# A block of four score heads at the head of a period, and the PSUM banks it takes

## The chip, the cores and the metric

The kernel runs on one core of one Trainium2 chip, as one launch. The metric is the device time of that launch in microseconds (us), the median of several runs. Five engines work side by side and meet through semaphores: TensorE (PE, its weight loads shown apart as PEld), VectorE (DVE), ScalarE (ACT), GpSimd (POOL) and SyncE (SP), which here issues every DMA. PSUM, where TensorE's results land, has eight banks of 512 fp32 columns.

## What is computed

Eight samples of 256 tokens by 256 features go through two layers. The first is an adapter whose weights are made per sample from a condition vector. The second is a transformer block with modulation: 16 attention heads of width 16, then an MLP of width 1024.

```python
# layer 0, per sample
down = relu(x @ (Wd + dWd).T + bd)
x = x + down @ (Wu + dWu).T + bu
# layer 1, per sample
h = layernorm(x) * g1 + b1
q, k, v = split(h @ W_qkv.T + b_qkv)            # 16 heads of 16
attn = softmax(q @ k.T / 4)
x = x + ((attn @ v) @ W_o.T + b_o) * a1
h = layernorm(x) * g2 + b2
x = x + (gelu_tanh(h @ W_f1.T + b_f1) @ W_f2.T + b_f2) * a2
```

## The kernel before

The whole work is unrolled in Python; each engine has one instruction list written out by hand, and the order in that list is the order of its queue. fp32 products are made of three fp32r products (high by high, high by low, low by high), so most matmuls come in threes from the helper `three` (L972).

A front part builds the per-sample adapter weights and projects q, k and v for all samples. Then the tensor engine's list runs a loop of periods, `for i in range(B)`, i = 0 to 7. Period i holds three samples at different stages:

- sample i has its attention. `score_pair(i, n)` (L1155) makes the transposed scores of heads n and n+1, each head in a bank of its own: four matmuls of 64 contraction rows, the two heads in the upper and lower half of the array. ACT takes the exponential of one head at a time (L655, `probs`), which frees the bank. `values(i, s, t)` (L1173) multiplies four heads' probabilities by v, with 32 columns of the array for each head;
- sample i+1 has its row maxima: `max_pair(i+1, n)` (L1131) makes two heads' scores once more, with 63 rows, in the banks `M_BANKS` = 3, 4, 5, and DVE reduces them (L792);
- sample c = i-2 ends its MLP (`mlp_out(c, 4..7)`, 128x128 matmuls of L972 on `wf` and `g`), and sample a = i-1 has its second layer norm's result transposed (`h2_transpose(a)`, L1012), turned into `h2T` by ACT (L498) and DVE (L777), and its MLP started (`mlp_in(a, ...)`).

Before, the score head n always stands in `S_BANKS[n % 3]`, banks 0, 1 and 2. So pair 2 (heads 2 and 3) takes banks 2 and 0 and needs the exponential of head 0, and pair 4 needs three exponentials. From i = 2 on, the tensor engine's list opens a period like this: pair 0; `mlp_out(c, 4)` (six matmuls); pair 2; `mlp_out(c, 5)` (six); `h2_transpose(a)` (four transposes); pair 4 with `max_pair(i+1, 0)`; `mlp_out(c, 6)` (six); pair 6 with `max_pair(i+1, 2)`; `values`. ACT's list is: exponentials of heads 0 to 3, `h2T_high(i-1)`, exponentials of heads 4 and on. `h2_transpose(a)` waits for `h2_ready`, the end of the layer norm: `rs` on POOL (L373), then `h` on DVE (L732). `mlp_out(c, 6)` waits for the last part of `g_lo` (DVE, L709).

Bank 4 (`M_BANKS[1]`) serves the row maxima of heads 1, 4, 7, 10 and 13 and, at the end of a period, the second quarter of `mlp_in`, which `gelu(c, 1)` reads; its count is in `gelu_done`.

Of the kernel before, what the change touches and what calls it, by code (L numbers as in the profile page):

```python
# [7 lines left out]
ACT = mybir.ActivationFunctionType  # L8
# [3 lines left out]
P = 256  # L12
# [3 lines left out]
NH, DH = 16, 16  # L16
# [45 lines left out]
S_BANKS = (0, 1, 2)  # L62
M_BANKS = (3, 4, 5)
# [5 lines left out]
def build(nc, x_tok, x_feat, cols_in, hbd_in, ident_in, base_in, small_w, wc_in, wqkv_in, wf1_in, wdelta_in,  # L69
          wf2_in, wo_in, rows_in, bcrow_in, out):  # L70
    ctx = ExitStack()
    with ctx:
# [3 lines left out]
        def at(name, shape, offset, dt=FP32):  # L76
            return nc.alloc_sbuf_tensor_at(name, shape, dt, offset=offset)
# [11 lines left out]
        def slot_at(i):  # L89
            return ring_at + i * CHUNK * 4  # L90
        q_stack = [at(f"q_stack{i}", [128, NE, G, P], slot_at(i), F32R) for i in range(2)]
        k_stack = [at(f"k_stack{i}", [128, NE, G, P], slot_at(2 + i), F32R) for i in range(2)]
        probs = [at(f"probs{i}", [128, PP, TT, P], slot_at(4 + i)) for i in range(2)]
# [72 lines left out]
        PS = ctx.enter_context(nc.psum_tensor("PS", [128, 8, 512], FP32))  # L166

        def bank(n):
            return PS[:, n, :]
# [58 lines left out]
        def down_bank(b):  # L228

            return B_Q if b == 1 else B_DN  # L230

        def f1_bank(c, m):

# [246 lines left out]
        def _(act):  # L480
# [164 lines left out]
            for i in range(B):  # L645
                for n in range(NH):
                    s, j = n // PP, n % PP
                    act.wait_ge(st_done, 8 * i + n // 2 + 1)
                    if i == 0 and n == 0:
                        act.wait_ge(down_done, B)  # L650
                    if i == 0 and n == PP:
                        act.wait_ge(qk_saved[0], 16 * (FRONTS // 2))
                    if s >= 2 and j == 0:
                        act.wait_ge(pv_done, SET * i + s - 1)
                    act.activation(probs[s % 2][:, j].rearrange("p t q -> p (t q)"), bank(S_BANKS[n % 3]), ACT.Exp,  # L655
                                   scale=DH ** -0.5).then_inc(exp_done, 1)
                    if i >= 1 and n == (5 if i == 1 else 3):
                        h2T_high(i - 1)
                    if n == 11:
                        copy_o(i, 0)  # L660
                    if i == 0 and n == 3:
                        act.wait_ge(h1tr_done, B)
                        act.wait_ge(v_done, B - 2)
                        high_of(h1T[1][0], (B_H1, B_DN), B - 1, M_G1, M_B1, 2).then_inc(h1T_hi, 1)
                    if i == 0 and n == 5:
                        k_high(B - 2, ACC)
                    if i == 0 and n >= 9 and n % 2 == 1:
                        weights_high(wf2, wf2_f, ld_wf2, (n - 9) // 2, 4)
                    if i == 0 and n == 13:
                        copy_v(B - 2, ACC)  # L670
                    if i == 1 and n == 3:
                        copy_v(B - 1, ACC)
                copy_o(i, 1)
                c = i - 1
                if i == 0:
                    copy_negmax(1)
                    oT_high(0)
                    q_high(B - 1, ACC)
                    k_high(B - 1, M_BANKS[1])
                else:  # L680
                    table(ACT.Gelu_apprx_tanh)
                    if i == 1:
                        act.wait_ge(w_lo, 3)
                    gelu(c, 0)
                    if i == 1:
                        act.wait_ge(qk_late_saved, 16 * 2)
                    if i == B - 1:
                        oT_high(i)
                    gelu_high(c, 0)
                    if i + 1 < B:  # L690
                        copy_negmax(i + 1)
                    gelu(c, 1)
                    if i + 1 < B:
                        oT_high(i)
                    gelu_high(c, 1)
                    for m in (2, 3):
                        gelu(c, m)
                        gelu_high(c, m)
                    if i + 1 < B:
                        table(ACT.Exp)  # L700
# [265 lines left out]
        def _(pe):  # L966
# [140 lines left out]
            def max_pair(b, n, banks=M_BANKS):  # L1107
                if n == 0:
                    pe.wait_ge(stacked[b % 2], 16 * 6 * (b // 2 + 1))
                    if b >= 3:  # L1110
                        pe.wait_ge(gelu_done, 4 * (b - 2))
                if b == 0 and n == 0:
                    pe.wait_ge(dve_cond, 4)
                if b == 0 and n >= 4 and banks[0] == M_BANKS[0]:

                    pe.wait_ge(sm_read, n if n - 2 not in (2, 8) else n - 2)
                if b >= 1 and n >= 2:
                    pe.wait_ge(sm_read, NH * b + n - 1)
                if n == 2 and b == 1:
                    pe.wait_ge(h1T_hi, B)  # L1120
                    pe.wait_ge(h1T_f_ready, B)
                if n == 0 and b == 2:
                    pe.wait_ge(k_lo, B)
                if n == 2 and b >= 2:
                    pe.wait_ge(h2T_hi, b - 1)
                    pe.wait_ge(h2T_f_ready, b - 1)
                for t in range(TT):
                    for r in range(RT):
                        g, e, _ = place(n + r)
                        row = r * ROWS  # L1130
                        m = pe.matmul(PS[:, banks[(n + r) % len(banks)], t * P:(t + 1) * P],  # L1131
                                      q_stack[b % 2][row:row + MROW, e, g, t * 128:(t + 1) * 128],
                                      k_stack[b % 2][row:row + MROW, e, g, :], start=True, stop=True)
                m.then_inc(sm_done, 1)
# [11 lines left out]
                    pe.matmul(PS[:, at_, 0:P], wqkv[0][:, 0, 0:128], wqkv[0][:, 0, 0:P], start=True, stop=True)  # L1146

            def score_pair(i, n):
                if n >= 2:
                    pe.wait_ge(exp_done, NH * i + n - 1)  # L1150
                for t in range(TT):
                    for r in range(RT):
                        g, e, _ = place(n + r)
                        row = r * ROWS
                        m = pe.matmul(PS[:, S_BANKS[(n + r) % 3], t * P:(t + 1) * P],  # L1155
                                      k_stack[i % 2][row:row + MROW + 1, e, g, t * 128:(t + 1) * 128],
                                      q_stack[i % 2][row:row + MROW + 1, e, g, :], start=True, stop=True)
                m.then_inc(st_done, 1)
# [157 lines left out]
            for n in range(NCHUNK // 2):  # L1316
# [4 lines left out]
                if n == 0:  # L1321
                    pe.wait_ge(ld_small, 16)
                    for f in range(KT):
                        m = pe.matmul(PS[:, 4, f * B:(f + 1) * B], wt1[:, f * 128:(f + 1) * 128], cond_t,
                                      start=True, stop=True)
# [55 lines left out]
            for i in range(B):  # L1381
# [3 lines left out]
                if i >= 1:  # L1385
                    pe.wait_ge(a1o_ready, i)
                for n in range(0, NH, RT):
                    score_pair(i, n)
                    if i == 1 and n in (2, 4):
                        keep_busy(M_BANKS[2], 6)  # L1390
                    if i == 1 and n == 4:
                        h2_transpose(a)
                    if i == 1 and n == 6:
                        pe.wait_ge(v_ready, B)
                        keep_busy(ACC, 8)
                    if n >= LAG and more:
                        max_pair(i + 1, n - LAG)
                    if n in (6, 10, 14):
                        values(i, (n - 6) // 4, 0)
                        values(i, (n - 6) // 4, 1)  # L1400
                    if c >= 0 and n in (0, 2, 4, 8):
                        mlp_out(c, (4, 5, 6, 6, 7)[n // 2])
                    if i == 0 and n == 0:
                        h1_transpose(B - 1)
                    if i == 0 and n in (2, 4):
                        if n == 2:
                            pe.wait_ge(q_lo, B - 1)
                        project_k(B - 2, ACC, (n // 4,))
                    if i == 0 and n in (10, 12):
                        if n == 10:  # L1410
                            pe.wait_ge(k_lo, B - 1)
                        project_v(B - 2, ACC, (n // 12,))
                    if i == 1 and n == 0:
                        project_v(B - 1, ACC, (1,))
                    if i >= 2 and n == 2:
                        h2_transpose(a)
                    if i == 1 and n in (8, 12):
                        if n == 8:
                            pe.wait_ge(v_ready, B)
                        mlp_in(a, 0, n // 12)  # L1420
                    if c >= 0 and n == 12:
                        pe.wait_ge(a2y_ready, c + 1)
                        mlp_in(a, 0, 0)
                        mlp_in(a, 0, 1)
# [117 lines left out]
```

## Time and profile before

| | |
|---|---|
| median of 3 runs | 332.83 us (332.78 to 332.97) |
| span of the profiled execution | 332.8 us |
| that execution's own time | 334.56 us |
| PE busy | 305.2 us, 92% |
| PEld busy | 237.1 us, 71% |
| DVE busy | 207.7 us, 62% |
| ACT busy | 207.2 us, 62% |
| POOL busy | 109.5 us, 33% |
| chain that ended last, by engine | PE 75%, DMA 11%, ACT 6%, DVE 3%, issue 2% |

The span runs from the first instruction to the last that the profile shows; the execution's own time holds 1.8 us around it. Starts are in us from the span's start. A matmul's duration has its pipeline in it, so matmuls overlap in the list and what one costs is read from start to start.

### The profile page before, as it was taken

What the parts mean: (1) busy time and instruction counts of PE and PEld (TensorE: products, weight loads), DVE (VectorE), ACT (ScalarE), POOL (GpSimd) and SP (SyncE); (2) the same over time, 40 slices, a digit from 0 to 9 for tenths busy, and PEclk for the clock granted to TensorE, in tenths of its full rate; (3) what the DMA queues carried; (4) which work ended last, traced back from release to release, by engine and by line L of the source; (5) the groups of instructions that cost most, each with busy time, mean ns of one, the idle gap of its engine ahead of it and who ended that gap; (6) DMA issues with size and microseconds to landing.
All of it is one profiled execution on the core that took longest, in us unless ns stands there. A gap on an engine that the chain in (4) does not pass through costs nothing.

```text
span 332.8 us, 6669 instructions
## 1 busy us (share of the span) xinstructions
PE 305.2 (92%) x2644; PEld 237.1 (71%) x2644; DVE 207.7 (62%) x420; ACT 207.2 (62%) x416; POOL 109.5 (33%) x100
## 2 busy tenths in 40 slices
PE   0589879979999899999999999999999999999996
PEld 0133228968889668779769769868877977967995
DVE  0022216856998876787686686787777697721852
ACT  0132104557675964778769759768777786886560
POOL 5000625565352540750440440431233233143220
PEclk9999999999999999999999999999999999999999
DMA  7999999949856236333053044024123211001000
GB/s 268 426 425 422 420 390 406 390 184 301 310 215 207 112 96 210 145 98 97 2 151 105 2 114 138 7 69 140 49 65 101 92 26 41 2 19 49 1 33 32
DMA packets 17743, 52.89 MB, mean 159 GB/s; under 512 B 2080, under 2 KB 4768, under 8 KB 14256
## 3 DMA queue, kind: packets, MB, share of 16 engines
q1 hardware_dynamic: 17712, 52.46, 43.5%
q8 instruction: 21, 0.34, 0.4%
q14 instruction: 10, 0.08, 0.1%
HBM read 41.82 MB, written 10.50 MB: 157 GB/s over the span
## 4 chain that ended last, share of the span: by engine, by line
PE 75%; DMA 11%; ACT 6%; DVE 3%; issue 2%; SPq 1%; POOL 1%; DVEq 0%; ACTq 0%; POOLq 0%
PE PS L972 38%; PE PS L1173 9%; PE PS L1155 7%; DMA ring<-wdelta_in 6%; PE PS L1131 5%; PE PS L1275 3%; DMA wqkv_f<-wqkv_in 3%; DMA base<-base_in 2%; PE PS L1005 2%; ACT h2T_hi L498 2%; PE PS L1183 2%; PE PS L998 2%; PE PS L987 1%; ACT probs L655 1%; PE PS L1012 1%
## 5 line engine op out<-in xcount | busy, mean ns | idle before, releaser
L792 DVE TENSOR_REDUCE negmax<-PS 128x2 f32<-128x512 f32 x128 | 82.3, 685 | 15.2 <-PE PS L1131 12.6
L655 ACT ACTIVATE probs<-PS 128x512 f32<-128x512 f32 x128 | 69.5, 598 | 29.4 <-PE PS L1155 28.6
L373 POOL TENSOR_TENSOR rs<-ve,neghalf 128x2 f32<-128x2 f32 x16 | 13.8, 864 | 90.4 <-DVE ve L723 90.0
L972 PE MATMUL PS<-wf_hi,g_hi 128*128 128x256 f32 x128 | 38.8, 303 | 0.0
L972 PE MATMUL PS<-h2T_hi,wf_hi 128*128 128x256 f32 x124 | 38.1, 308 | 0.0
L1275 PE MATMUL PS<-ring,hbd 128*32 128x512 f32 x128 | 26.0, 690 | 12.7 <-DMA base<-base_in 11.3
L972 PE MATMUL PS<-wf_lo,g_hi 128*128 128x256 f32 x128 | 36.2, 283 | 0.0
L972 PE MATMUL PS<-wf_hi,g_lo 128*128 128x256 f32 x128 | 36.1, 282 | 0.0
L972 PE MATMUL PS<-h2T_lo,wf_hi 128*128 128x256 f32 x124 | 34.9, 282 | 0.0
L972 PE MATMUL PS<-h2T_hi,wf_lo 128*128 128x256 f32 x124 | 34.9, 281 | 0.0
L1173 PE MATMUL PS<-probs,v_all 128*32 128x256 f32 x512 | 34.3, 385 | 0.2 <-ACT probs L655 0.2
L1155 PE MATMUL PS<-q_stack,k_stack 64*128 64x256 f32 x256 | 32.1, 329 | 1.8 <-ACT probs L655 0.8
L1155 PEld LDWEIGHTS PS<-q_stack,k_stack 64*128 64x128 f32 x256 | 19.1, 184 | 15.3 <-ACT probs L655 10.1
L571 ACT ACTIVATE gelu_f<-PS,cols 128x256 f32<-128x256 f32 x64 | 26.4, 464 | 2.6 <-PE PS L1229 2.4
L1131 PE MATMUL PS<-k_stack,q_stack 63*128 63x256 f32 x256 | 27.6, 296 | 0.2
L709 DVE TENSOR_TENSOR g_lo<-gelu_f,g_hi 128x512 fp32r<-128x512 f32 x32 | 22.0, 687 | 8.7 <-ACT g_hi L580 8.7
L832 DVE SCALAR_TENSOR_TENSOR w_ad<-PS,base 128x512 f32<-128x512 f32 (+2 forms) x11 | 8.6, 815 | 29.5 <-PE PS L1284 26.3
L972 PEld LDWEIGHTS PS<-wf_hi,g_hi 128*128 128x128 f32 x128 | 24.3, 190 | 3.2
L1131 PEld LDWEIGHTS PS<-k_stack,q_stack 63*128 63x128 f32 x256 | 19.4, 186 | 8.5 <-DVE negmax L792 6.7
L972 PEld LDWEIGHTS PS<-h2T_hi,wf_hi 128*128 128x128 f32 x124 | 23.5, 190 | 2.6 <-DVE negmax L792 1.0
L972 PEld LDWEIGHTS PS<-wf_lo,g_hi 128*128 128x128 f32 x128 | 24.5, 191 | 0.0
L972 PEld LDWEIGHTS PS<-wf_hi,g_lo 128*128 128x128 f32 x128 | 24.5, 191 | 0.0
(140 smaller groups left out, 669.1 us busy)
## 6 DMA issues: line engine op xcount, KB each, us to landing
ring<-wdelta_in SPq DMA_DIRECT2D x15, 1024.0 KB, 17.1
qk_scr<-qk_parts SPq DMA_DIRECT2D x7, 1024.0 KB, 6.1
q_stack<-qk_scr SPq DMA_DIRECT2D x24, 256.0 KB, 3.3
k_stack<-qk_scr SPq DMA_DIRECT2D x24, 256.0 KB, 3.5
wf_f<-wf_in SPq DMA_DIRECT2D x2, 1024.0 KB, 13.1
a<-a_scr SPq DMA_DIRECT2D x8, 256.0 KB, 3.3
out<-X SPq DMA_DIRECT2D x7, 256.0 KB, 2.6
ring<-wdelta_in SPq DMA_DIRECT2D x2, 512.0 KB, 20.1
```

The costliest lines, as they stand in the source:

```text
L373: pool.tensor_tensor(rs[:, :], ve[:, :], neghalf[:, :], ALU.pow).then_inc(rs_ready, 1)
L498: last = act.activation(out_[:, f, :], PS[:, banks[f], 0:P], ACT.Identity, scale=mod[:, g + f, b:b + 1], bias=mod[:, beta + f, b:b + 1])
L571: last = act.activation(gelu_f[:, f, :], PS[:, f1_bank(c, m), f % 2 * P:(f % 2 + 1) * P], ACT.Gelu_apprx_tanh, bias=column(C_BF1 + f))
L655: act.activation(probs[s % 2][:, j].rearrange("p t q -> p (t q)"), bank(S_BANKS[n % 3]), ACT.Exp, scale=DH ** -0.5).then_inc(exp_done, 1)
L709: return dve.tensor_tensor(lo, x, hi.bitcast(FP32), ALU.subtract)
L792: dve.tensor_reduce(negmax[:, :, r * NE * G + e * G + g], bank2(banks[n % len(banks)]), AX.X, ALU.max, negate=True).then_inc(sm_read, 1)
L832: dve.scalar_tensor_tensor(w_ad[:, b0:b1, c0:c0 + nc_].rearrange("p b c -> p c b"), at_.rearrange("p (c b) -> p c b", b=B)[:, :, b0:b1], D ...
L972: m = pe.matmul(out_, lhs[a], rhs[c], start=first and i == 0 and a == c == 0, stop=last and i == n - 1 and a == 1, **kw)
L1131: m = pe.matmul(PS[:, banks[(n + r) % len(banks)], t * P:(t + 1) * P], q_stack[b % 2][row:row + MROW, e, g, t * 128:(t + 1) * 128], k_stac ...
L1155: m = pe.matmul(PS[:, S_BANKS[(n + r) % 3], t * P:(t + 1) * P], k_stack[i % 2][row:row + MROW + 1, e, g, t * 128:(t + 1) * 128], q_stack[i ...
L1173: m = pe.matmul(PS[32 * j:32 * j + 32, VAL, s % 2 * P:(s % 2 + 1) * P], v_all[:, i, t, c:c + 32], probs[s % 2][:, j, t, :], start=t == 0, ...
L1275: m = pe.matmul(PS[to:to + 32, b2 % 2, :], hbd[:, k, :], data[:, k, j, :], start=k == 0, stop=k == KH - 1)
```

## The change

Only periods i = 2 to 7 change. Heads 0 to 3 get four banks of their own: 0, 1, 2 and bank 4, the fourth head's, which belongs to the row maxima. Head n from 4 on takes `S_BANKS[(n - 1) % 3]`, one place on. Pair 2 moves to directly behind pair 0, ahead of `mlp_out(c, 4)`, and waits for all gelus of sample i-2 instead of the exponential of head 0. Pair 4 waits for two exponentials in place of three. `max_pair(i+1, 0)`, which writes banks 3 and 4, gets one wait more, for four exponentials of the period. The waits of pairs 6 to 14 keep their numbers. No matmul, activation or DMA is added or removed, and no other list than the tensor engine's changes its order.

```diff
+        def s_bank(i, n):
+
+            if i < 2 or n < 3:
+                return S_BANKS[n % 3]
+            return M_BANKS[1] if n == 3 else S_BANKS[(n - 1) % 3]
@@
-                    act.activation(probs[s % 2][:, j].rearrange("p t q -> p (t q)"), bank(S_BANKS[n % 3]), ACT.Exp,
+                    act.activation(probs[s % 2][:, j].rearrange("p t q -> p (t q)"), bank(s_bank(i, n)), ACT.Exp,
@@ max_pair
                     if b >= 3:
                         pe.wait_ge(gelu_done, 4 * (b - 2))
+
+                        pe.wait_ge(exp_done, NH * (b - 1) + 4)
@@ score_pair
-                if n >= 2:
+                if i >= 2 and n == 2:
+                    pe.wait_ge(gelu_done, 4 * (i - 1))
+                elif i >= 2 and n == 4:
+                    pe.wait_ge(exp_done, NH * i + 2)
+                elif n >= 2:
                     pe.wait_ge(exp_done, NH * i + n - 1)
@@
-                        m = pe.matmul(PS[:, S_BANKS[(n + r) % 3], t * P:(t + 1) * P],
+                        m = pe.matmul(PS[:, s_bank(i, n + r), t * P:(t + 1) * P],
@@ the loop of the periods
                 for n in range(0, NH, RT):
-                    score_pair(i, n)
+                    if i < 2 or n != 2:
+                        score_pair(i, n)
+                    if i >= 2 and n == 0:
+                        score_pair(i, 2)
```

## Rows read from the trace of the kernel before

**Rows 1.** The page, part 1: busy time of each engine, share, instructions.
```profile
PE 305.2 (92%) x2644; PEld 237.1 (71%) x2644; DVE 207.7 (62%) x420; ACT 207.2 (62%) x416; POOL 109.5 (33%) x100
```

**Rows 2.** Busy time by stretch, two whole periods: stretch, length, each engine, clock, DMA, GB/s.
```profile
157.78:184.09 26.31, 26.05 (x256) 21.25 (x255) 19.66 (x38) 20.18 (x39) 7.61 (x7) 1.00 0.27 82
...
262.96:289.27 26.31, 26.06 (x255) 21.25 (x254) 19.66 (x38) 20.18 (x39) 7.61 (x7) 1.00 0.08 22
```

**Rows 3.** Waits in period 3 (184.0 to 210.3): who waited, total, times, longest.
```profile
PEld PS L1155 <- ACT probs L655: 1.3, 4, 0.4
...
PEld PS L1131 <- DVE negmax L792: 0.8, 2, 0.4
```

**Rows 4.** The chain that ended last, in period 3: start, length, what.
```profile
187.32 0.56 ACT h2T_hi L498
...
188.46 0.50 ACT probs L655
...
189.00 0.51 PE PS L1155 x4
```

**Rows 5.** Timeline, PE, opening of period 3: start, length, engine, line, count, idle before.
```profile
184.09 0.50 PE L1155 MATMUL PS<-q_stack,k_stack 64*128 64x256 f32 x4
...
184.52 0.39 PE L972 MATMUL PS<-wf_hi,g_hi 128*128 128x256 f32 x1
...
184.74 0.28 PE L972 MATMUL PS<-wf_lo,g_hi 128*128 128x256 f32 x1
...
184.86 0.28 PE L972 MATMUL PS<-wf_hi,g_lo 128*128 128x256 f32 x1
...
185.22 0.28 PE L972 MATMUL PS<-wf_hi,g_lo 128*128 128x256 f32 x1
...
185.43 0.50 PE L1155 MATMUL PS<-q_stack,k_stack 64*128 64x256 f32 x4
...
185.86 0.39 PE L972 MATMUL PS<-wf_hi,g_hi 128*128 128x256 f32 x1
...
186.08 0.28 PE L972 MATMUL PS<-wf_lo,g_hi 128*128 128x256 f32 x1
...
186.68 0.60 PE L1012 MATMUL PS<-ident,h 128*128 128x128 f32 x4
...
187.21 0.50 PE L1155 MATMUL PS<-q_stack,k_stack 64*128 64x256 f32 x4
```

**Rows 6.** Timeline, the other engines in the same stretch.
```profile
184.63 1.09 ACT L655 ACTIVATE probs<-PS 128x512 f32<-128x512 f32 x2 [1.26 <-PE PS L1155]
...
185.20 0.74 DVE L732 TENSOR_SCALAR h<-X,mv,rs 128x256 f32<-128x256 f32 x2 [0.59 <-POOL rs L373]
...
185.97 1.09 ACT L655 ACTIVATE probs<-PS 128x512 f32<-128x512 f32 x2 [0.25 <-PE PS L1155]
...
186.58 0.46 PEld L1012 LDWEIGHTS PS<-ident,h 128*128 128x128 f32 x4
...
187.32 1.15 ACT L498 ACTIVATE h2T_hi<-PS,mod 128x256 fp32r<-128x256 f32 x2 [0.26 <-PE PS L1012]
...
188.36 2.27 ACT L655 ACTIVATE probs<-PS 128x512 f32<-128x512 f32 x4
```

**Rows 7.** Timeline, a score pair with a max pair behind it, twice.
```profile
187.43 0.31 PEld L1131 LDWEIGHTS PS<-k_stack,q_stack 63*128 63x128 f32 x4
...
187.55 0.40 PE L1131 MATMUL PS<-k_stack,q_stack 63*128 63x256 f32 x4
...
187.88 0.39 PE L972 MATMUL PS<-wf_hi,g_hi 128*128 128x256 f32 x1
...
188.57 0.28 PE L972 MATMUL PS<-wf_hi,g_lo 128*128 128x256 f32 x1
...
192.24 0.51 PE L1155 MATMUL PS<-q_stack,k_stack 64*128 64x256 f32 x4
...
192.79 1.08 ACT L655 ACTIVATE probs<-PS 128x512 f32<-128x512 f32 x2 [0.49 <-PE PS L1155]
...
192.91 1.07 PE L1173 MATMUL PS<-probs,v_all 128*32 128x256 f32 x16
```

## The prediction

> **What bounds the kernel now.** I read the page's busy times first: the tensor engine is busy 92% of the span, and no other engine passes 71% [rows 1]. Then busy time by stretch, cut at the starts of the first score pair of each period: the periods from 2 on are 26.3 us long, all alike, with PE busy 26.05 us at a granted clock of 1.00 [rows 2]. Two of the six rows stand there. So a period is a full TensorE queue, and what shortens it is work that queue no longer does or gaps it no longer has. The list of waits of one period shows what holds the queue: only exponentials (1.3 us of weight-load idleness in 4 places) and row maxima (0.8 us in 2), and no DMA [rows 3]. Most of that idleness is no loss, as a weight load is idle while matmuls still run; the chain says where it is real.
>
> The chain of period 3 leaves PE once near the change: from the transposes of h2 to the two ACT instructions for h2T (start 187.32), to the exponential of head 4 (188.46), and back to PE with score pair 6 at 189.00 [rows 4]. Had PE not waited there, pair 6 would have followed the last matmul of mlp_out(c, 6), started at 188.57 [rows 7], after the 0.21 us that a change from these matmuls to scores takes (185.22 to 185.43 [rows 5]), so at 188.78. The wait costs 0.22 us a period. It hangs on the transposes, which PE itself does, so if they start earlier by some amount, pair 6 does too.
>
> **What the second pair costs where it stands.** All in rows 5, start to start. Matmuls of the MLP follow each other every 0.12 us (184.74 to 184.86). From the last of mlp_out(c, 4) at 185.22 to the second of mlp_out(c, 5) at 186.08 is 0.86 us. Without pair 2 between, it would be two steps, 0.24 us. So pair 2 there costs 0.86 - 0.24 = 0.62 us: 0.21 into the pair, 0.43 for it (185.43 to 185.86), and 0.10 more for the first matmul behind it (0.22 to its follower, not 0.12).
>
> **What it costs behind pair 0.** No row shows two score pairs in a row. The nearest is a score pair with a max pair behind it, also four matmuls on half the array's rows: from 187.21 [rows 5] to the next MLP matmul at 187.88 [rows 7] is 0.67 us. Pair 0 alone, to the next MLP matmul, is 0.43 us (184.09 to 184.52 [rows 5]). So a second pair adds 0.24 us. The same 0.67 stands at the pairs started at 192.24, whose `values` follow at 192.91 [rows 7]. I take 0.24. The other bound is that pair 2 costs as much as a pair alone, 0.43. Below 0.24 I see nothing: that is two steps of 0.12, the pace at which 256 columns go through.
>
> The Trainium skill, in "TensorEngine Tiling (Array Packing)", section Tiling Modes, says that a change of tiling mode drains the engine. This trace agrees: 0.21 and 0.10 us beyond pace are seen on the two sides of each lone pair [rows 5].
>
> **Sum.** 0.62 - 0.24 = 0.38 us a period; with the other bound, 0.62 - 0.43 = 0.19 us. Six periods change: 6 x 0.38 = 2.28 us, or 6 x 0.19 = 1.14 us.
>
> **Does all of it reach the end?** I set up the new opening of period 3 with pair 0 still at 184.09. The block's first MLP matmul starts at 184.09 + 0.67 = 184.76; twelve MLP matmuls and the step behind them take 0.22 + 11 x 0.12 = 1.54 us; transposes at 186.30, where they were at 186.68 [rows 5]; pair 4 at 186.83 and max pair 0 at 187.17, with the old distances. Four things could hold this up.
>
> The layer norm: h ends at 185.20 + 0.74 = 185.94, and the transposes' weight load, now at 186.58 [rows 6], would be at 186.20. 0.26 us are left. That chain starts from the output projection in the period before, which keeps its distance to pair 0.
>
> ACT: the exponentials of heads 0 and 1 start at 184.63, 0.54 us after their pair. Those of heads 2 and 3 start at 185.97 after an idle 0.25 us [rows 6]; this idleness goes, as their pair ends by 184.9. Four in a row take 2.27 us (the row at 188.36 [rows 6]), so ACT is free at 184.63 + 2.27 = 186.90. h2T_hi starts 0.64 us behind the transposes (186.68 to 187.32), so at 186.94. The two meet within 0.04 us: ACT allows at most 187.32 - 186.90 = 0.42 us a period, just over what PE gives. What is late next is ACT's row of exponentials, and a further cut on PE here would bring nothing.
>
> Pair 4: it needs two exponentials, done by 185.72 (184.63 + 1.09). It doesn't wait. It doesn't now either: three are done by 187.06 and it starts at 187.21, after its transposes.
>
> The added wait: max pair 0 needs four exponentials, 186.90. Its weight load runs 0.12 us ahead of its matmul (187.43 to 187.55 [rows 7]), so at 187.05. 0.15 us are left. Behind the waiting instruction stand mlp_out(c, 6), pair 6, its max pair and `values`; DVE waits for the maxima. But even if the exponentials were no earlier than now, 185.97 + 1.09 = 187.06 [rows 6], that is 0.01 us late, and the 0.22 us at pair 6 lie behind it as cover. I cost it at nothing; as instructions, waits already satisfied, the changed waits of pairs 2 and 4 too. The gelus that pair 2 waits for stand on ACT's list ahead of the first exponential and of 1.26 us in which ACT waits [rows 6].
>
> From the transposes on nothing changes its distance: h2T, exponential 4, pair 6, all pairs behind, `values`. DVE's h2T_f and row maxima and POOL's h2T_lo start from the same transposes. SP's list is not touched; its loads are called from the scores' and maxima's ends and move with them. Period 7 has no max pairs but opens alike, so it gives the same.
>
> So the whole 0.38 us should pass, six times. Span 332.8 - 2.3 = 330.5 us. That execution took 334.56 us, 1.8 us more than its span, while the runs' median of 332.83 us is close to the span itself; I take the difference off the median: 332.83 - 2.28 = 330.55 us, call it 330.5 (0.7% faster).
>
> **Rivals.**
>
> *A pair in the block costs as much as one alone.* Then PE saves 0.19 us a period: 331.7 us. For it: the block reads other weights with the same half of the array as the pair before. Against it: the max pair's weight loads start at 187.43, while the score pair's matmuls run from 187.21 to 187.71 [rows 5, 7]. "TensorE: Matmul & The Clock Gate" of the Trainium skill, in Part 3, says that a weight load overlaps matmuls in flight only where the row group differs. By that rule the block's second pair would load only as the first one's matmuls end, which gives this rival's time; the trace speaks against it by the row at 187.43. Chance 0.12.
>
> *The gain is hidden: ACT's exponentials bind.* If the block held back the first exponential, or four in a row with a matmul in the neighbouring bank went slower than at 188.36, then h2T and pair 6 come as late as before. From a delay of 0.04 us on it eats the gain one for one, and at 0.42 us (first exponential at 185.05) nothing is left: 332.8 us. A delay by one extra pair, 0.24 us, leaves 0.18 us a period: 331.75 us. Against it: at 192.79 an exponential starts 0.55 us after its pair's start at 192.24, ahead of the block's end at 192.91 [rows 7], so signals come out of the middle of such a block. Chance of no measurable change: 0.08; of a part lost: inside the range, 0.07.
>
> *Slower.* The same place, further: the signal of pair 0 reaches ACT only when the array has drained for the next mode, so at the block's end plus a pair's lag, 184.09 + 0.67 + 0.54 = 185.30. Then four exponentials end at 187.57, h2T starts 0.25 us later than now, and max pair 0 with all behind it waits for head 3 too. The price is 6 x 0.25 = 1.5 us: 334.3 us. It decides from a first exponential later than 185.05. The row at 192.79 speaks against it. Chance 0.05.
>
> *It gives more.* PE's pace says no; ACT's 0.42 us a period is the cap unless the exponentials themselves run closer: 332.83 - 2.52 = 330.3 us. Chance 0.03.
>
> **The numbers.** Forecast as summed 0.65, the four rivals 0.12 + 0.15 + 0.05 + 0.03. The range goes from below the cap, 330.1, to past the dear pair and the partly bound ACT, 331.9; outside are no change and slower. About 0.2% (0.7 us) is what a measurement of this kernel can tell from no change, so faster means below 332.16 us: 0.65 + 0.12 + 0.07 + 0.03 = 0.87. Within 0.2%: 0.08. Slower: 0.05.
>
> **What the changed kernel's profile would show.** Pair 0 and pair 2 merged as eight score matmuls, the next MLP matmul 0.67 us after the first (right) or 0.86 us (first rival). Four exponentials in one row of 2.27 us, 0.54 us behind pair 0, with no 0.25 us gap. h2T_hi 2.3 us after the first exponential, not 2.69. Pair 4 0.53 us behind the transposes, its max pair 0.34 us behind it with no idleness from `probs`. Pair 6 still waits for an exponential. Periods of 25.9 us in place of 26.3. The prediction is wrong if the opening shrinks by 0.38 us and the period does not, for then some engine holds a clock of its own that I took to follow PE.

## The result, and the profile after

The changed kernel takes 330.75 us (330.56 to 330.94, 4 runs) where the kernel before takes 332.87 us (332.78 to 332.97, 4 runs). The ratio is 0.9934, with a 95% interval of 0.9918 to 0.995: faster by 2.1 us, against 2.28 us forecast. A second comparison on one chip, told below, gives 2.25 us.

Busy time by stretch of the changed kernel, two stretches as long as a period, each cut 0.21 us behind the start of a pair 0: stretch, length, then each engine's busy time and instructions, clock, DMA share, GB/s. They answer to [rows 2].

```profile
156.67:182.59 25.92, 25.68 (x256) 21.14 (x256) 19.66 (x38) 20.07 (x39) 7.60 (x8) 1.00 0.25 83
...
260.33:286.25 25.92, 25.68 (x256) 21.14 (x256) 19.67 (x38) 20.07 (x39) 7.61 (x8) 1.00 0.07 22
```

A period is 25.92 us where it was 26.3 us, and TensorE's busy time falls by 0.37 us at the same number of matmuls. So the time came out of TensorE's own list, not out of a pause in it.

The opening of period 3, timeline of the changed kernel, TensorE with two of its weight loads (L1167 is the score line, L978 the MLP's, L1018 the transposes', L1139 the row maxima's). It answers to [rows 5, 7].

```profile
182.38 0.74 PE L1167 MATMUL PS<-q_stack,k_stack 64*128 64x256 f32 x8
183.05 0.19 PEld L978 LDWEIGHTS PS<-wf_hi,g_hi 128*128 128x128 f32 x1
183.05 0.39 PE L978 MATMUL PS<-wf_hi,g_hi 128*128 128x256 f32 x1
183.15 0.19 PEld L978 LDWEIGHTS PS<-wf_lo,g_hi 128*128 128x128 f32 x1
183.27 0.28 PE L978 MATMUL PS<-wf_lo,g_hi 128*128 128x256 f32 x1
...
184.59 0.60 PE L1018 MATMUL PS<-ident,h 128*128 128x128 f32 x4
185.12 0.30 PEld L1167 LDWEIGHTS PS<-q_stack,k_stack 64*128 64x128 f32 x4 [0.17 <-ACT probs L661]
185.12 0.50 PE L1167 MATMUL PS<-q_stack,k_stack 64*128 64x256 f32 x4
...
185.46 0.40 PE L1139 MATMUL PS<-k_stack,q_stack 63*128 63x256 f32 x4
185.79 0.39 PE L978 MATMUL PS<-wf_hi,g_hi 128*128 128x256 f32 x1
...
186.91 0.51 PE L1167 MATMUL PS<-q_stack,k_stack 64*128 64x256 f32 x4
```

The two pairs are one block of eight matmuls, and the next MLP matmul starts 0.67 us behind its start. From pair 0 to pair 4 it is 2.74 us (182.38 to 185.12) where it was 3.12 us (184.09 to 187.21 [rows 5]): 0.38 us. Pair 4 still follows its transposes by 0.53 us, the max pair follows pair 4 by 0.33 to 0.34 us, pair 6 follows the transposes by 2.32 us as before. The idleness at 185.12 is the weight load's, while transposes still run; the same 0.17 us stood there before.

The other engines in that stretch, same view. They answer to [rows 6].

```profile
182.93 2.07 ACT L661 ACTIVATE probs<-PS 128x512 f32<-128x512 f32 x4 [1.25 <-PE PS L1167]
...
183.49 0.74 DVE L738 TENSOR_SCALAR h<-X,mv,rs 128x256 f32<-128x256 f32 x2 [0.59 <-POOL rs L379]
...
184.49 0.46 PEld L1018 LDWEIGHTS PS<-ident,h 128*128 128x128 f32 x4
...
185.23 1.15 ACT L504 ACTIVATE h2T_hi<-PS,mod 128x256 fp32r<-128x256 f32 x2 [0.23 <-PE PS L1018]
...
186.27 2.28 ACT L661 ACTIVATE probs<-PS 128x512 f32<-128x512 f32 x4
```

The four exponentials run without a gap, and take 2.07 us, not 2.27 us. ACT then idles 0.23 us until the transposes are there; the forecast left it 0.04 us. h ends at 184.23, 0.26 us ahead of the transposes' weight load, as worked out.

The six openings are alike. From pair 0 of period 2 to the span's end it was 332.8 - 157.8 = 175.0 us (start of the first period in [rows 2]); now it is 172.7 us, from the row below to a span of 329.2 us. The difference is 2.3 us. The rest of the 3.6 us between the two spans (332.8 and 329.2 us) lies ahead of that row, where the two kernels have the same instructions; it isn't the change's.

```profile
156.46 0.74 PE L1167 MATMUL PS<-q_stack,k_stack 64*128 64x256 f32 x8
```

### The profile page after: what moved, and what is told of

The parts are those of the page before. It is cut to its first block, busy times and chain, and to the rows that moved or that the text cites. A ratio compares the mean times of both kernels' runs of the same rounds, so it can differ in the third digit from the quotient of the medians.

```text
span 329.2 us, 6669 instructions
## 1 busy us (share of the span) xinstructions
PE 302.7 (92%) x2644; PEld 235.9 (72%) x2644; DVE 207.6 (63%) x420; ACT 206.6 (63%) x416; POOL 109.4 (33%) x100
## 4 chain that ended last, share of the span: by engine, by line
PE 75%; DMA 11%; ACT 6%; DVE 3%; issue 2%; SPq 1%; POOL 1%; DVEq 0%; ACTq 0%; POOLq 0%
PE PS L978 38%; PE PS L1185 9%; PE PS L1167 7%; DMA ring<-wdelta_in 6%; PE PS L1139 5%; PE PS L1287 3%; DMA wqkv_f<-wqkv_in 3%; PE PS L1011 2%; DMA base<-base_in 2%; ACT h2T_hi L504 2%; PE PS L1195 2%; PE PS L1004 2%; PE PS L993 1%; ACT probs L661 1%; PE PS L1018 1%
## 5 line engine op out<-in xcount | busy, mean ns | idle before, releaser
L978 PE MATMUL PS<-h2T_hi,wf_hi 128*128 128x256 f32 x124 | 38.2, 308 | 0.0
L978 PE MATMUL PS<-wf_hi,g_hi 128*128 128x256 f32 x128 | 38.2, 298 | 0.0
L978 PE MATMUL PS<-wf_lo,g_hi 128*128 128x256 f32 x128 | 36.2, 283 | 0.0
L978 PE MATMUL PS<-wf_hi,g_lo 128*128 128x256 f32 x128 | 36.1, 282 | 0.0
L978 PE MATMUL PS<-h2T_lo,wf_hi 128*128 128x256 f32 x124 | 34.9, 282 | 0.0
L978 PE MATMUL PS<-h2T_hi,wf_lo 128*128 128x256 f32 x124 | 34.9, 282 | 0.0
L1167 PE MATMUL PS<-q_stack,k_stack 64*128 64x256 f32 x256 | 30.5, 324 | 1.9 <-ACT probs L661 1.0
L1167 PEld LDWEIGHTS PS<-q_stack,k_stack 64*128 64x128 f32 x256 | 18.7, 185 | 14.5 <-ACT probs L661 10.1
L1139 PE MATMUL PS<-k_stack,q_stack 63*128 63x256 f32 x256 | 27.6, 296 | 0.2
L978 PEld LDWEIGHTS PS<-wf_hi,g_hi 128*128 128x128 f32 x128 | 24.4, 191 | 2.4
L1139 PEld LDWEIGHTS PS<-k_stack,q_stack 63*128 63x128 f32 x256 | 19.4, 186 | 8.5 <-DVE negmax L798 6.7
L978 PEld LDWEIGHTS PS<-h2T_hi,wf_hi 128*128 128x128 f32 x124 | 23.5, 190 | 2.6 <-DVE negmax L798 1.0
L978 PEld LDWEIGHTS PS<-wf_lo,g_hi 128*128 128x128 f32 x128 | 24.5, 191 | 0.0
L978 PEld LDWEIGHTS PS<-wf_hi,g_lo 128*128 128x128 f32 x128 | 24.5, 191 | 0.0
```

What stands on the lines that cost most here:

```text
L978: m = pe.matmul(out_, lhs[a], rhs[c], start=first and i == 0 and a == c == 0, stop=last and i == n - 1 and a == 1, **kw)
L1167: m = pe.matmul(PS[:, s_bank(i, n + r), t * P:(t + 1) * P], k_stack[i % 2][row:row + MROW + 1, e, g, t * 128:(t + 1) * 128], q_stack[i % 2 ...
```

## The experiments

The theory: the gain is the price of a change between half-array and full-array matmuls, paid around each lone pair and once for a block, and it passes whole because all that follows hangs on the transposes. The rivals: looser waits bring it; order alone brings it; a pair costs the same anywhere. Two more questions were how much room ACT has, and whether the 0.22 us gap ahead of pair 6 can be filled. Where a run's row is shown, starts are compared within that run.

### Order undone, banks and waits kept

```diff
-                    if i < 2 or n != 2:
-                        score_pair(i, n)
-                    if i >= 2 and n == 0:
-                        score_pair(i, 2)
+                    score_pair(i, n)
```

> The changed kernel with only the order undone: pair 2 stands between mlp_out(c, 4) and mlp_out(c, 5) again, the four banks and all changed waits stay. Theory (the gain is in what surrounds pair 2 on TensorE): the opening from pair 0 to pair 4 is 3.12 us again, the period 26.3 us, the time 332.8 to 332.9 us, all of the gain gone. Rival (the looser waits and the fourth bank bring the gain): the time stays at 330.7 us.

333.06 us, ratio to before 1.0001 (0.9989 to 1.0012). In this kernel's trace pair 4 starts 3.12 us behind pair 0 again (182.78 to 185.90). The chain has h2T in two successive periods 26.30 us apart:

```profile
186.01 0.57 ACT h2T_hi L504
...
212.31 0.57 ACT h2T_hi L504
```

The fourth bank and the looser waits alone give nothing. The whole gain is in the place of pair 2.

### Order kept, the three old banks and waits

```diff
-            if i < 2 or n < 3:
-                return S_BANKS[n % 3]
-            return M_BANKS[1] if n == 3 else S_BANKS[(n - 1) % 3]
+            return S_BANKS[n % 3]
...
-                        pe.wait_ge(exp_done, NH * (b - 1) + 4)
...
-                if i >= 2 and n == 2:
-                    pe.wait_ge(gelu_done, 4 * (i - 1))
-                elif i >= 2 and n == 4:
-                    pe.wait_ge(exp_done, NH * i + 2)
-                elif n >= 2:
+                if n >= 2:
```

> The changed kernel's order with the old three banks and old waits: pair 2 directly behind pair 0, but it needs the first exponential. That ends 0.54 + 0.60 us after pair 0's start, so pair 2 would start at 1.18 us instead of some 0.45 and be followed after 0.43 by the MLP: the first MLP matmul 1.61 us behind pair 0's start against 0.67. Theory (the bank is there to let the block stand without a wait): 0.94 us a period lost against the changed kernel, 6 x 0.94 = 5.6 us, 336.4 us, slower than before. Rival (order alone is enough, the wait is covered): 330.7 us.

336.53 us, ratio 1.0106 (1.0092 to 1.012). Timeline of this kernel, TensorE:

```profile
183.10 0.50 PE L1159 MATMUL PS<-q_stack,k_stack 64*128 64x256 f32 x4
184.30 0.50 PE L1159 MATMUL PS<-q_stack,k_stack 64*128 64x256 f32 x4 [0.69 <-ACT probs L659]
184.73 0.39 PE L976 MATMUL PS<-wf_hi,g_hi 128*128 128x256 f32 x1
```

Pair 2 waits for the first exponential and starts 1.20 us behind pair 0 (1.18 expected); the MLP follows at 1.63 us, against 0.67 us. 6 x 0.96 = 5.8 us lost against the changed kernel, 5.8 us measured (336.53 - 330.75, taken on two chips). So order needs the bank, and the bank is worth nothing without the order.

### One more pair, in the block and alone

The extra pair, `extra_pair`, has the operands of pair 2 and writes banks 3 and 5, unread; its definition is left out of the cuts below. In the first kernel it stands behind pair 2, in the second between `mlp_out(c, 4)` and `mlp_out(c, 5)`.

```diff
                     if i >= 2 and n == 0:
                         score_pair(i, 2)
+                        extra_pair(i)
```

> The changed kernel with one more score pair (four matmuls, results not used, banks 3 and 5) directly behind pair 2 in periods 2 to 7. It measures what one more pair costs inside a block. Theory (only the first pair of a block pays for the change of mode): 0.24 us a period, a block of twelve matmuls of 0.91 us to the next MLP matmul, 6 x 0.24 = 1.4 us, 332.2 us. Rival of the prediction (each pair costs as one alone): 0.43 us a period, 333.3 us.

```diff
                         mlp_out(c, (4, 5, 6, 6, 7)[n // 2])
+                        if n == 0:
+                            extra_pair(i)
```

> The changed kernel with the same extra pair put between mlp_out(c, 4) and mlp_out(c, 5), alone among MLP matmuls. Theory: 0.62 us a period, as read for pair 2 before the change, 6 x 0.62 = 3.7 us, 334.5 us. Rival (the place doesn't matter, a pair is a pair): the same as the extra pair in the block, 332.2 us.

In the block: 332.06 us, ratio to before 0.9969 (0.9957 to 0.9981), so 1.3 us above the changed kernel, 0.22 us a period. Alone: 334.53 us, ratio 1.0044 (1.0031 to 1.0057), 3.8 us above it, 0.63 us a period. The changed kernel was timed on another chip, so the traces are the better measure: from one pair 0 to the next it is 26.15 us with the pair in the block (182.34 to 208.49 in the chain) and 26.52 us with the pair alone (182.77 to 209.29), 0.23 and 0.60 us more than 25.92. Timeline of the first:

```profile
182.27 0.74 PE L1167 MATMUL PS<-q_stack,k_stack 64*128 64x256 f32 x8
182.85 0.40 PE L1177 MATMUL PS<-q_stack,k_stack 64*128 64x256 f32 x4
183.18 0.39 PE L978 MATMUL PS<-wf_hi,g_hi 128*128 128x256 f32 x1
```

and of the second:

```profile
184.07 0.28 PE L978 MATMUL PS<-wf_hi,g_lo 128*128 128x256 f32 x1
184.28 0.50 PE L1177 MATMUL PS<-q_stack,k_stack 64*128 64x256 f32 x4
184.71 0.38 PE L978 MATMUL PS<-wf_hi,g_hi 128*128 128x256 f32 x1
184.93 0.28 PE L978 MATMUL PS<-wf_lo,g_hi 128*128 128x256 f32 x1
```

Twelve matmuls in a block take 0.91 us to the MLP, eight took 0.67: the third pair adds 0.24 us. Alone, the same pair takes 0.86 us from MLP matmul to second MLP matmul, less two steps of 0.12, 0.62 us. This is the prediction's sum measured by itself: 0.62 - 0.24 = 0.38 us. The rival by which a pair costs 0.43 us also in a block is out.

### Four full-array matmuls in the same place

```diff
                         mlp_out(c, (4, 5, 6, 6, 7)[n // 2])
+                        if n == 0:
+                            keep_busy(M_BANKS[0], 4)
```

> The changed kernel with four more matmuls of the MLP's own shape (128 rows, 128x256, results not used) between mlp_out(c, 4) and mlp_out(c, 5): the place of the lone extra pair, and as many matmuls, but no change of mode. Theory (what a lone pair costs beyond 0.24 us is the change of mode): four steps of 0.12, 0.48 us a period, 6 x 0.48 = 2.9 us, 333.6 us, less than the 0.62 us of the lone half-array pair though each of these uses the whole array. Rival (interrupting the MLP's accumulation for another bank costs it): 0.62 us or more a period, 334.5 us or more.

333.58 us, ratio 1.0018 (1.0009 to 1.0027): 2.8 us above the changed kernel measured beside it (330.79 us), 0.47 us a period. Timeline of this kernel:

```profile
184.25 0.64 PE L1154 MATMUL PS<-wqkv_hi 128*128 128x256 f32 x4
184.73 0.28 PE L978 MATMUL PS<-wf_hi,g_hi 128*128 128x256 f32 x1
184.85 0.28 PE L978 MATMUL PS<-wf_lo,g_hi 128*128 128x256 f32 x1
```

Four steps of 0.12 us; the first MLP matmul behind takes 0.28 us and is followed after 0.12, where behind a score pair it takes 0.38 us and is followed after 0.22. Leaving the accumulation for another bank costs nothing, changing between half and full array does. What the change consists of stays open. Where it happens, the profile has the weight load start with its matmul, as at 183.05 in the changed kernel, and elsewhere 0.12 us ahead of it (183.15 and 183.27). Whether the 0.38 us is the array running empty, or weight loads that no longer run ahead, no run here separates. Four matmuls that use the whole array cost less (0.48 us) than four that use half of it and stand alone (0.62 us), and twice as much as those in a block (0.24 us), where four matmuls, two on each half, take the time of two steps.

### How much room ACT has

Small activations, results unused, behind the exponential of head 3 and ahead of `h2T_high`: one (128x1), three (128x20, the cut below) and six (128x10).

```diff
+                    if i >= 2 and n == 3:
+                        for k in range(3):
+                            act.activation(extra[:, i - 2, k], cols[:, 0:20], ACT.Exp)
                     if i >= 1 and n == (5 if i == 1 else 3):
                         h2T_high(i - 1)
```

> The changed kernel with one more small activation (128x1, 0.2 us in the profile) on ScalarE behind the exponential of head 3 in periods 2 to 7, ahead of h2T_high. It measures ACT's slack there. The prediction gave ACT 0.04 us of slack: then 0.16 us a period is lost, 6 x 0.16 = 1.0 us, 331.7 us. The changed kernel's trace shows ACT idle 0.23 us ahead of h2T_hi and the four exponentials in 2.07 us and not 2.27: then nothing is lost, 330.7 us.

> The changed kernel with three small activations (128x20, from a constant tile) on ScalarE behind the exponential of head 3 in periods 2 to 7, ahead of h2T_high. One small one (0.20 to 0.22 us) cost nothing. Theory (ACT's slack is 0.23 us a period): if the three add 0.6 us, h2T_hi starts 0.37 us later and the loss is 6 x 0.37 = 2.2 us, 333.0 us; in any case the period grows by what they add less 0.23 us. If they cost nothing, ACT isn't on this path at all.

> The changed kernel with six small activations on ScalarE behind the exponential of head 3, ahead of h2T_high. One took 0.22 us, three took 0.46 us and ran up to the start of h2T_hi without delaying it. So six take some 0.82 us, 0.36 us beyond the slack. Theory (the transposes, h2T, exponential 4 and pair 6 are a chain whose delay passes whole): 6 x 0.36 = 2.2 us lost against the changed kernel, 332.9 us, as slow as before the change. Rival (there is more cover, behind pair 6): 330.7 us.

One: 331.23 us (330.51 to 331.88), ratio to before 0.9939 (0.9925 to 0.9954), against the changed kernel's 0.9934. The prediction's 0.04 us of room would have made it 331.7 us; the median alone is between the two, so the trace has to decide. Timeline of ACT:

```profile
183.82 2.07 ACT L662 ACTIVATE probs<-PS 128x512 f32<-128x512 f32 x4 [1.26 <-PE PS L1171]
185.75 0.22 ACT L666 ACTIVATE extra<-scrap 128x1 f32<-128x1 f32 x1
186.12 1.15 ACT L505 ACTIVATE h2T_hi<-PS,mod 128x256 fp32r<-128x256 f32 x2
```

h2T_hi starts 2.30 us behind the first exponential, as in the changed kernel (182.93 to 185.23): nothing is lost. Its periods in the chain are 25.92 us too (157.42, 183.35, 209.26), and what this execution takes longer lies ahead of the first changed opening. Three: 330.7 us, ratio 0.9927 (0.9915 to 0.9939). They fill the room to the end:

```profile
182.54 2.07 ACT L662 ACTIVATE probs<-PS 128x512 f32<-128x512 f32 x4 [1.26 <-PE PS L1171]
184.46 0.46 ACT L666 ACTIVATE extra<-cols 128x20 f32<-128x20 f32 x3
184.84 1.15 ACT L505 ACTIVATE h2T_hi<-PS,mod 128x256 fp32r<-128x256 f32 x2
```

Six: 331.36 us, ratio 0.9949 (0.9936 to 0.9961), 0.6 us above the changed kernel beside it, where 2.2 us were expected.

```profile
182.62 2.07 ACT L662 ACTIVATE probs<-PS 128x512 f32<-128x512 f32 x4 [1.27 <-PE PS L1171]
184.55 0.73 ACT L666 ACTIVATE extra<-cols 128x10 f32<-128x10 f32 x6
185.15 1.04 ACT L505 ACTIVATE h2T_hi<-PS,mod 128x256 fp32r<-128x256 f32 x2
186.05 2.31 ACT L662 ACTIVATE probs<-PS 128x512 f32<-128x512 f32 x4
```

Two things were off. Six take 0.73 us, not 0.82. And h2T_hi starts 2.53 us behind the first exponential, 0.23 later than in the changed kernel, but the exponential behind it comes 3.43 us behind, only 0.09 later than there (182.93 to 186.27). h2T_hi is two instructions, of which the second waits on DVE's first half of the same work (`half_whole`); the pair took 1.04 us here and 1.15 us elsewhere. In the changed kernel both engines start at 185.23, and ACT's second instruction starts at 185.81, behind DVE's first half of 0.54 us. Here it is DVE that waits for ACT before its second half, so its first had ended at 185.46 (185.76 less 0.30), ahead of ACT's second start at 185.61:

```profile
185.76 0.54 DVE L787 TENSOR_SCALAR h2T_f<-PS,mod 128x256 f32<-128x256 f32 x1 [0.30 <-ACT h2T_hi L505]
```

So 0.1 us of the 1.15 is ACT's wait for DVE, and a late start swallows it. Pair 6 follows the first exponential by 4.10 us against 3.98 us (182.93 to 186.91), by this row of the six-activation kernel:

```profile
186.72 0.50 PE L1171 MATMUL PS<-q_stack,k_stack 64*128 64x256 f32 x4 [0.27 <-ACT probs L662]
```

So it is 0.12 us late, and 6 x 0.12 = 0.7 us is about what was lost. (From the openings at 156.04 to 286.20 its periods are 26.03 us, 0.11 us above 25.92.) So the chain does pass a delay on, but ACT has about 0.1 us more room than its idle row shows.

### Filling the gap ahead of pair 6

Three of the six matmuls of `mlp_out(c, 7)` are moved from behind pair 8 to behind `mlp_out(c, 6)`.

```diff
-                        mlp_out(c, (4, 5, 6, 6, 7)[n // 2])
+                        if n == 8:
+                            mlp_out(c, 7, (1,))
+                        else:
+                            mlp_out(c, (4, 5, 6)[n // 2])
+                        if n == 4:
+                            mlp_out(c, 7, (0,), False)
```

> The changed kernel with the first half of mlp_out(c, 7) (three matmuls, tile 0) moved from behind pair 8 to behind mlp_out(c, 6), ahead of pair 6, where TensorE waits for the exponential of head 4. Theory (0.22 us a period are a true gap on TensorE, the only one in the opening): 0.36 us of work moves in, pair 6 starts 0.14 us later than now, 0.22 us a period are gained, 6 x 0.22 = 1.3 us, 329.4 us. Rival (pair 6 later holds up ACT or the row maxima, whose rows run without a gap there): 330.7 us or, if the delay of 0.14 us is paid in full, up to 331.6 us.

330.45 us, ratio to before 0.9922 (0.991 to 0.9935): 0.3 us below the changed kernel, 0.4 us by the two ratios, where 1.3 were expected, and its periods are 25.9 us like the changed kernel's. The gap was filled, and up to pair 10 the gain is there. In the chain of the changed kernel the block and pair 10 of period 3 are these:

```profile
182.45 0.67 PE PS L1167 x8
...
190.23 0.43 PE PS L1167 x4
```

and in the chain of this one:

```profile
182.12 0.67 PE PS L1167 x8
...
189.68 0.44 PE PS L1167 x4
```

7.78 us against 7.56 us, the 0.22 us of the gap. Then it goes. Timeline of this kernel, TensorE:

```profile
189.61 0.51 PE L1167 MATMUL PS<-q_stack,k_stack 64*128 64x256 f32 x4
189.95 0.47 PE L1139 MATMUL PS<-k_stack,q_stack 63*128 63x256 f32 x4
190.35 1.07 PE L1185 MATMUL PS<-probs,v_all 128*32 128x256 f32 x16
191.35 0.50 PE L1167 MATMUL PS<-q_stack,k_stack 64*128 64x256 f32 x4
191.71 0.50 PE L1139 MATMUL PS<-k_stack,q_stack 63*128 63x256 f32 x4
```

A score pair with its max pair takes 0.74 us here at pair 10 (189.61 to 190.35) instead of 0.67, and the max pair behind pair 12 is drawn out to 0.50 us. DVE's rows of the same stretch show who is late:

```profile
189.17 1.29 DVE L798 TENSOR_REDUCE negmax<-PS 128x2 f32<-128x512 f32 x2 [0.38 <-PE PS L1139]
190.38 0.68 DVE L834 TENSOR_TENSOR a2y<-PS,a 128x512 f32<-128x512 f32 x1
190.97 2.57 DVE L798 TENSOR_REDUCE negmax<-PS 128x2 f32<-128x512 f32 x4
```

From 189.17 DVE has no pause, and a2y stands between the row maxima of heads 5 and 6 on its list, 0.68 us that the next max pairs wait for. The rival named in the expectation, the row maxima, holds. Moving a2y one row maximum on, with the moved matmuls kept, tests it:

```diff
-                    if n == 5 and i >= 2:
+                    if n == 6 and i >= 2:
                         mlp_scaled(i - 2)
```

> The changed kernel with three matmuls of mlp_out(c, 7) ahead of pair 6, as tried before, and DVE's a2y (0.68 us) moved one row maximum later, behind head 6 in place of head 5. In the run without the second edit 0.22 us were gained up to pair 10 and given back at the max pairs 6 and 8, held by the row maxima and a2y on DVE (0.07 and 0.12 us beyond a block's 0.67). Theory: the 0.12 us at max pair 8 go, 6 x 0.12 = 0.7 us below that run, 329.7 to 330.0 us. Rival (DVE's total bounds this stretch): no better than 330.45 us.

> The changed kernel again, unchanged, for a comparison on one chip: 330.7 us.

> The changed kernel with three matmuls of mlp_out(c, 7) ahead of pair 6 and a2y one row maximum later, again, beside the changed kernel on the same chip: 0.9 us below it, 329.8 us.

329.81 us, ratio to before 0.9898 (0.9886 to 0.9911). On the next chip, side by side: the changed kernel 330.79 us, ratio 0.9933 (0.992 to 0.9945), and this one 329.87 us, ratio 0.9903 (0.989 to 0.9917), with 333.04 us for the kernel before. So 0.9 us better than the changed kernel, and 3.2 us better than the one before. The chain of this second run has the openings of two successive periods 25.76 us apart:

```profile
182.12 0.67 PE PS L1167 x8
...
207.88 0.67 PE PS L1167 x8
```

That is 0.16 us below 25.92; of the 0.22 us gap, 0.06 stay with DVE at pair 10, which with its max pair still takes 0.74 us in this trace. The move of a2y alone, without the moved matmuls, wasn't run; in the changed kernel pair 10 with its max pair takes 0.67 us (190.16 to 190.83), so nothing is held there that it could free.

## Why the prediction was right, and where it wasn't

**What bounds.** Right. Periods are a full TensorE queue, and 0.38 us taken out of it shorten the period by 0.38 us.

**Pair 2 where it stood, 0.62 us.** Right, and measured by itself: 0.62 us from start to start, 0.60 to 0.63 us a period. The sentence that finds "0.21 and 0.10 us beyond pace" around a lone pair misreads one figure: 0.21 us is the whole step into the pair, of which 0.12 is the pace and 0.09 the extra. The 0.38 us are 0.09 on the way in, 0.19 for the pair itself (0.43 against 0.24) and 0.10 behind it; the sum isn't touched.

**Pair 2 in the block, 0.24 us.** Right. It was read from a neighbour, a score pair with a max pair behind it. The block of eight has the same 0.67 us, and a third pair adds 0.24 us again. The upper bound of 0.43 us, which the first rival took, was not met. Nor was the rule of the Trainium skill ("TensorE: Matmul & The Clock Gate", Part 3), by which a weight load overlaps matmuls in flight only where the row group differs: this trace doesn't agree with it. The row at 187.43, which the prediction holds against the rule, leaves a way out, since the matmuls of the pairs alternate between the halves of the array. The row at 183.15 doesn't: that weight load of 128 rows starts inside a matmul of 128 rows (183.05 to 183.44), and the MLP's steps of 0.12 us are shorter than one weight load of 0.19 us. In the blocks, two steps for each further four matmuls leave no room for loads that wait, either.

**The sum, 2.28 us.** 2.12 us in the first comparison and 2.25 us in the second; the part of the trace behind the first changed opening is 2.3 us shorter.

**What holds it up.** The layer norm was left 0.26 us, and has it. Pair 4 and the added wait for four exponentials cost nothing, as costed. The step that failed is ACT's: "Four in a row take 2.27 us", and from it that ACT "allows at most 0.42 us a period", 0.04 us more than TensorE gives. The row at 188.36 [rows 6] isn't four exponentials in a row: the third needs pair 6, which started at 189.00, and a pair's exponential follows it by 0.54 us, so that some 0.2 us of waiting are inside the merged row. Without a wait four take 2.07 us: one takes 0.60 us (the mean of all 128 on the changed kernel's page of the profile) and two take 1.09, so the second adds 0.49, and four take 0.60 + 3 x 0.49. The page "ScalarE: Activation LUTs" of the Trainium skill, in "What ACT_TABLE_LOAD costs", says that back-to-back activations overlap by about 93 ns; this trace is close to it, 0.60 us for one and 0.49 us from one to the next, so 0.11 us. The cap mis-sized by 0.2 us lay beyond what TensorE gave, so it didn't touch the forecast. It did make the sentence "a further cut on PE here would bring nothing" wrong as far as ACT goes: ACT has 0.23 us of idleness there, and six added activations cost 0.1 us less than that leaves to expect. No run cut PE's work there further, and the layer norm would allow 0.26 us. The rival "it gives more" had its price from the same wrong cap.

**The rivals by mechanism.** A held-back first exponential, which both "the gain is hidden" and "slower" needed, didn't occur: it starts 0.55 us behind pair 0 (182.38 to 182.93), in the middle of the block. The run with three banks shows what a wait in that place costs: 5.8 us.

## What to carry to other kernels

Where the tensor engine's list is full, count the changes between matmuls on half the array and on the whole: a lone group of four cost 0.62 us here and the same group behind its like 0.24 us. What kept the groups apart here was a wait for a bank, and a bank that was idle at that time, though another stage owns it, bought the block; without the bank the same order lost 3.6 us. Before a gap is filled, look at the engine whose queue runs without a pause next, and before a merged row is used as a pace, check that its last instructions could start without a wait.

## What the runs showed of the hardware that wasn't expected

Small activations one behind the other cost less each than one alone: one of 128x1 takes 0.20 to 0.22 us by itself, three of 128x20 take 0.46 us, six of 128x10 0.73 us, so about 0.1 us for each further one. And the change between half and full array is paid partly behind the change: the first full-array matmul takes 0.38 to 0.39 us in place of 0.28, and its follower starts 0.22 us later in place of 0.12, which the row of the score pair itself doesn't show.
